# Routed experts: gate and up in five fp32r passes, the down product in plain fp32

**Profiler page.** The page is one execution under the profiler, slowest core; times in us unless marked ns, Lnnn a source line. Parts: engine busy times, 40 slices in busy tenths (PEclk is TensorE's granted clock), DMA queues, the critical chain, the costliest instruction groups (busy, mean ns, idle before and its releaser), DMA issues. The chain is left out here.

```text
span 745.0 us, 12134 instructions
## 1 busy us (share of the span) xinstructions
PE 649.9 (87%) x4512; PEld 616.3 (83%) x4512; DVE 344.0 (46%) x781; ACT 257.4 (35%) x495; POOL 215.2 (29%) x237
## 2 busy tenths in 40 slices
PE   6999998658999978997899978997961999999993
PEld 5979796458999868997799878995851999999992
DVE  3253324516210632015481358806995666666661
ACT  4532221047421836228432655214310222222220
POOL 0240412002621014200332004312433555555333
PEclk9999999889557977589957987567985999999998
DMA  8523414161100320005000040007100588887741
GB/s 301 163 80 112 117 32 127 51 156 29 44 1 1 67 43 1 1 0 106 1 0 0 15 92 0 0 0 221 54 20 18 123 213 215 213 213 215 201 111 12
DMA packets 28909, 62.77 MB, mean 84 GB/s; under 512 B 4452, under 2 KB 18468, under 8 KB 28868
## 3 DMA queue, kind: packets, MB, share of 16 engines
q1 hardware_dynamic: 24264, 58.71, 29.1%
q0 software_dynamic: 4608, 3.55, 3.1%
HBM read 51.62 MB, written 10.62 MB: 84 GB/s over the span
## 5 line engine op out<-in xcount | busy, mean ns | idle before, releaser
L1165 PE MATMUL bank<-xgm,wgm 128*128 128x144 f32 x384 | 82.4, 297 | 0.8 <-ACT xgm L1244 0.5
L1166 PE MATMUL bank<-xgr,wgr 128*128 128x144 f32 x384 | 80.0, 291 | 0.0
L877 POOL TENSOR_TENSOR pr<-pr,ri 72x288 f32<-72x288 f32 x32 | 21.2, 662 | 199.7 <-DVE ri L939 199.4
L736 PE MATMUL bank<-pt,vp 72*128 72x72 f32 x256 | 67.7, 359 | 5.8 <-ACT os L838 5.8
L737 PE MATMUL bank<-pt,vp 72*128 72x72 f32 x256 | 67.5, 358 | 0.0
L1165 PEld LDWEIGHTS bank<-xgm,wgm 128*128 128x128 f32 x384 | 61.0, 195 | 3.3 <-issue 1.2
L736 PEld LDWEIGHTS bank<-pt,vp 72*128 72x128 f32 x256 | 56.5, 272 | 6.9 <-ACT os L838 6.9
L1166 PEld LDWEIGHTS bank<-xgr,wgr 128*128 128x128 f32 x384 | 61.3, 194 | 0.0
L714 PE MATMUL bank<-km,qm 128*72 128x72 f32 x256 | 48.7, 290 | 13.0 <-DMA vp<-v_scratch 11.8
L1249 ACT ACTIVATE sl<-bank 128x288 f32<-128x288 f32 x48 | 19.7, 410 | 112.1 <-PE bank L1166 112.0
L737 PEld LDWEIGHTS bank<-pt,vp 72*128 72x128 f32 x256 | 56.5, 272 | 0.0
(11 more groups left out here) (199 smaller groups left out, 1839.6 us busy)
## 6 DMA issues: line engine op xcount, KB each, us to landing
wgm<-in_Wgu SPq DMA_DIRECT2D x16, 768.0 KB, 5.6
wd<-in_Wd SPq DMA_DIRECT2D x16, 576.0 KB
v_scratch<-vtok SPq DMA_DIRECT2D x12, 576.0 KB, 3.6
vp<-v_scratch SPq DMA_DIRECT2D x4, 1728.0 KB
wgr<-in_Wgu SPq DMA_DIRECT2D x16, 384.0 KB, 7.0
xraw<-in_xT SPq DMA_DIRECT2D x3, 864.0 KB, 7.3
vtok<-in_W SPq DMA_DIRECT2D x6, 384.0 KB, 6.4
x3Tm<-in_Wqp SPq DMA_DIRECT2D x6, 384.0 KB, 3.3
```

Of the source, the lines that this page charges most:

```text
L736: pe.matmul(B[6][:, cs], vp[:, v0:v0 + DM], pt[:, b % 2, cs], start=True, stop=True)
L1165: pe.matmul(o, wgm[u][:, f:f + 128], xgm[u][:, :], start=True, stop=False)
L1166: ins = pe.matmul(o, wgr[u][:, f:f + 128], xgr[u][:, :], start=False, stop=True)
```

**Timings so far.**

| what | before |
|---|---|
| median of 3 runs | 746.62 us |
| the profiled execution's own time | 747.73 us |
| its span, first to last instruction | 745.0 us |
| first gate/up matmul of the routed experts | at 575.70 us |
| 600 to 640 us: PE busy, clock, DMA | 40.00 of 40.00 us, 1.00, 207 GB/s |
| 680 to 720 us: PE busy, clock, DMA | 40.00 of 40.00 us, 1.00, 192 GB/s |
| 600 to 640 us: DVE busy, ACT busy | 25.13 us, 10.19 us |
| weights loaded for each expert | 768 + 384 KB gate/up, 576 KB down |
| issue to landing, 600 to 740 us, median | 4.9 us (768 KB), 6.5 us (384 KB behind it) |

**Computes.**

```python
scores = jax.nn.sigmoid(x @ gate_weight.T)
topk_score, topk_ids = jax.lax.top_k(scores.T, capacity)      # capacity 144
xg = x[topk_ids]                                              # [16, 144, 192]
gate = jax.nn.silu(jnp.einsum('ecd,efd->ecf', xg, Wg))
up = jnp.einsum('ecd,efd->ecf', xg, Wu)
out = jnp.einsum('ecf,edf->ecd', gate * up, Wd)
out = out * topk_score[..., None]
y = jnp.zeros((n, d), x.dtype).at[topk_ids.reshape(-1)].add(out.reshape(-1, d))
```

**Change tried.** Gate and up now take fp32r operands. ACT writes the high part of the main weight rows (gh), and of the rest rows into the upper half of gs; DVE subtracts to get the low part of the main rows (gl), and that of the rest rows into the lower half of gs. The tokens are split in the same way (xh, xl, and xs, xt with high and low halves stacked). Five matmuls replace two. The down product multiplies the fp32 activations by the fp32 weights in one matmul where there were three. The waits that let SyncE reload a buffer change too.

```diff
             wgm = [sb(f"wgm{u}", [DM, 2 * F_EXP]) for u in range(2)]
-            wgr = [sb(f"wgr{u}", [128, 2 * F_EXP]) for u in range(2)]
+            wgr = [sb(f"wgr{u}", [DR, 2 * F_EXP]) for u in range(2)]
+            gh = [sb(f"gh{u}", [DM, 2 * F_EXP], F32R) for u in range(2)]
+            gl = [sb(f"gl{u}", [DM, 2 * F_EXP], F32R) for u in range(2)]
+            gs = [sb(f"gs{u}", [128, 2 * F_EXP], F32R) for u in range(2)]
...
@@ sync
-                        sp.wait_ge(s_gu, (e - 2) * ITEMS + ITEMS)
+                        sp.wait_ge(s_gl, 2 * (e - 1))
                         load_gu(e, u)
-                        sp.wait_ge(s_wdl, e - 1)
+                        sp.wait_ge(s_y, e - 1)
                         load_d(e, u)
@@ tensor, gate_up
-                            pe.matmul(o, wgm[u][:, f:f + 128], xgm[u][:, :], start=True, stop=False)
-                            ins = pe.matmul(o, wgr[u][:, f:f + 128], xgr[u][:, :], start=False, stop=True)
+                            fs = slice(f, f + 128)
+                            pe.matmul(o, gh[u][:, fs], xh[u][:, :], start=True, stop=False)
+                            pe.matmul(o, gl[u][:, fs], xh[u][:, :], start=False, stop=False)
+                            pe.matmul(o, gh[u][:, fs], xl[u][:, :], start=False, stop=False)
+                            pe.matmul(o, gs[u][:, fs], xs[u][:, :], start=False, stop=False)
+                            ins = pe.matmul(o, gs[u][:, fs], xt[u][:, :], start=False, stop=True)
@@ tensor, down
-                        parts = [(a, w, k) for k in range(KF) for a, w in
-                                 ((ah[u], wdh[u]), (ah[u], wdl[u]), (al[u], wdh[u]))]
...
+                        for k in range(KF):
+                            if h == 0 and k == KF - 2:
+                                pe.wait_ge(s_prod, e * ITEMS + ITEMS)
+                            ins = pe.matmul(B[6 + u][0:HC, h * 256:h * 256 + D], act32[u][:, k, h * HC:(h + 1) * HC],
+                                            wd[u][:, k, :], start=(k == 0), stop=(k == KF - 1))
@@ tensor, turn
-                    pe.wait_ge(s_xga, e + 1)
-                    pe.wait_ge(s_xgd, e + 1)
-                    pe.wait_ge(s_wgu[u], 32 * i + 32)
+                    pe.wait_ge(s_xga, 3 * (e + 1))
+                    pe.wait_ge(s_xgd, 3 * (e + 1))
+                    pe.wait_ge(s_gl, 2 * (e + 1))
                     gate_up(e, u, 0)
@@ scalar, turn (main_high and rest_high copy 128x1536 and 64x1536)
-                    act.activation(wdh[u][:, :, :], wd[u][:, :, :], ACT.Copy).then_inc(s_wdh, 1)
+                    more = not isinstance(e, int) or e < E - 1
+                    if more:
+                        main_high(*((i + 1, 0) if u else (i, 1)))
                     silu(e, u, 0)
+                    if more:
+                        rest_high(1 - u)
                     silu(e, u, 1)
-                    if not isinstance(e, int) or e < E - 1:
-                        tokens_main(e + 1, 1 - u)
+                    if more:
+                        tokens_high(e + 1, 1 - u)
                     silu(e, u, 2)
@@ vector
+                def tokens_low(e, u):
+                    dve.wait_ge(s_xga, 3 * e + 1)
+                    dve.tensor_tensor(xl[u][:, :], B[5][:, 0:CAP], xh[u][:, :].bitcast(F32), ALU.subtract).then_inc(s_xgd, 1)
+                    dve.wait_ge(s_xga, 3 * e + 3)
+                    high = xs[u][0:DR, :].bitcast(F32)
+                    dve.tensor_tensor(xs[u][DR:128, :], B[4][DR:128, 0:CAP], high, ALU.subtract).then_inc(s_xgd, 1)
+                    dve.tensor_tensor(xt[u][0:DR, :], B[4][DR:128, 0:CAP], high, ALU.subtract).then_inc(s_xgd, 1)
+
+                def main_low(e, u):
+                    dve.wait_ge(s_gh, 2 * e + 1)
+                    dve.tensor_tensor(gl[u][:, :], wgm[u][:, :], gh[u][:, :].bitcast(F32), ALU.subtract).then_inc(s_gl, 1)
+
+                def rest_low(e, u):
+                    dve.wait_ge(s_gh, 2 * e + 2)
+                    dve.tensor_tensor(gs[u][DR:128, :], wgr[u][:, :], gs[u][0:DR, :].bitcast(F32),
+                                      ALU.subtract).then_inc(s_gl, 1)
...
@@ vector, turn (product is now one multiplication instead of multiply, copy, subtract)
                     product(e, u, 0)
-                    dve.wait_ge(s_wdh, e + 1)
-                    dve.tensor_tensor(wdl[u][:, :, :], wd[u][:, :, :], wdh[u][:, :, :].bitcast(F32),
-                                      ALU.subtract).then_inc(s_wdl, 1)
+                    if more:
+                        main_low(e + 1, 1 - u)
                     if not isinstance(e, int) or e > 0:
                         weighted(e - 1, 1 - u)
                     product(e, u, 1)
-                    if not isinstance(e, int) or e < E - 1:
-                        tokens_rest(e + 1, 1 - u)
+                    if more:
+                        rest_low(e + 1, 1 - u)
+                        tokens_low(e + 1, 1 - u)
                     product(e, u, 2)
```

More of the change, by code:

```diff
@@ L997, in vit_moe_kernel @@
             wgm = [sb(f"wgm{u}", [DM, 2 * F_EXP]) for u in range(2)]
-            wgr = [sb(f"wgr{u}", [128, 2 * F_EXP]) for u in range(2)]
+            wgr = [sb(f"wgr{u}", [DR, 2 * F_EXP]) for u in range(2)]
+            gh = [sb(f"gh{u}", [DM, 2 * F_EXP], F32R) for u in range(2)]
+            gl = [sb(f"gl{u}", [DM, 2 * F_EXP], F32R) for u in range(2)]
+            gs = [sb(f"gs{u}", [128, 2 * F_EXP], F32R) for u in range(2)]
             wd = [sb(f"wd{u}", [128, KF, D]) for u in range(2)]
             xg = sb("xg", [HC, E, 2, D])
-            xgm = [sb(f"xgm{u}", [DM, CAP]) for u in range(2)]
-            xgr = [sb(f"xgr{u}", [128, CAP]) for u in range(2)]
+            xh = [sb(f"xh{u}", [DM, CAP], F32R) for u in range(2)]
+            xl = [sb(f"xl{u}", [DM, CAP], F32R) for u in range(2)]
+            xs = [sb(f"xs{u}", [128, CAP], F32R) for u in range(2)]
+            xt = [sb(f"xt{u}", [128, CAP], F32R) for u in range(2)]
             sl = sb("sl", [128, 2, 2, CAP])
[L1004 to L1008, removed]
+            act32 = [sb(f"act32{u}", [128, KF, CAP]) for u in range(2)]
             ys = [sb(f"ys{u}", [HC, 2, D]) for u in range(2)]
@@ L1033, in vit_moe_kernel @@
             s_xgd = sem("s_xgd")
+            s_gh = sem("s_gh")
+            s_gl = sem("s_gl")
             s_gu = sem("s_gu")
@@ L1036, in vit_moe_kernel @@
             s_prod = sem("s_prod")
[L1037 to L1040, removed]
             s_y = sem("s_y")
@@ L1058, in load_gu @@
                     sp.dma_start(wgm[u][:, :], Wgu[ds(e, 1), 0:DM, :].rearrange("a p f -> (a p) f")).then_inc(s_wgu[u], 16)
-                    sp.dma_start(wgr[u][0:DR, :], Wgu[ds(e, 1), DM:D, :].rearrange("a p f -> (a p) f")).then_inc(s_wgu[u], 16)
+                    sp.dma_start(wgr[u][:, :], Wgu[ds(e, 1), DM:D, :].rearrange("a p f -> (a p) f")).then_inc(s_wgu[u], 16)
                 def load_d(e, u):
@@ L1106, in _ @@
                 pe.wait_ge(s_ws, 2 * 16)
-                pe.wait_ge(s_pad, 5)
+                pe.wait_ge(s_pad, 1)
                 gate_up_sh(0, 0)
@@ L1148, in turn_tokens @@
                     pe.wait_ge(s_gath[e], 32)
-                    wait(pe, s_xga, e)
-                    wait(pe, s_xgd, e)
+                    wait(pe, s_xga, 3 * e)
+                    wait(pe, s_xgd, 3 * e)
                     for h in range(2):
@@ L1170, in down @@
                     e = 2 * i + u
-                    pe.wait_ge(s_wdl, e + 1)
-                    pe.wait_ge(s_act, e * ITEMS + ITEMS - 1)
-                    if not isinstance(e, int) or e >= 2:
+                    pe.wait_ge(s_wd[u], 16 * i + 16)
+                    pe.wait_ge(s_prod, e * ITEMS + ITEMS - 1)
+                    if e >= 2:
                         pe.wait_ge(s_ys, 2 * e - 2)
                     for h in range(2):
-                        parts = [(a, w, k) for k in range(KF) for a, w in
-                                 ((ah[u], wdh[u]), (ah[u], wdl[u]), (al[u], wdh[u]))]
[L1179 to L1183, removed]
+                        for k in range(KF):
[3 more added lines that the diff above has]
+                                            wd[u][:, k, :], start=(k == 0), stop=(k == KF - 1))
                     ins.then_inc(s_y, 1)
@@ L1240, in _, with tokens_high @@
                 output_sh(NG - 1)
-                def tokens_main(e, u):
+                def tokens_high(e, u):
                     act.wait_ge(s_xgt, e + 1)
-                    act.activation(xgm[u][:, :], B[5][:, 0:CAP], ACT.Copy).then_inc(s_xga, 1)
+                    act.activation(xh[u][:, :], B[5][:, 0:CAP], ACT.Copy).then_inc(s_xga, 1)
+                    act.activation(xs[u][0:DR, :], B[4][DR:128, 0:CAP], ACT.Copy).then_inc(s_xga, 1)
+                    act.activation(xt[u][DR:128, :], B[4][DR:128, 0:CAP], ACT.Copy).then_inc(s_xga, 1)
                 def silu(e, u, n):
@@ L1250, in silu, with main_high, rest_high @@
```

(45 more changed lines are left out.)

**Outcome.** Change in run time: +10.9%.

The changed kernel takes 827.14 us, the median of 4 runs (824.59 to 832.40), against 746.59 us before: a ratio of 1.1085 with a 95% interval of 1.1025 to 1.1144. It is 80.5 us slower. The prediction was 763 us, with a range of 754 to 782, so the direction was right and the size far too small.

A forecast was written before the change was run, and what follows sets the result against it. TensorE's work bounds each 9.65 us turn; waiting for VectorE's low parts makes it 10.55, 0.9 longer. Over 15 turns 13.5 us, plus 0.8 at the start, gives 761; possible late loads make 763 us likeliest, range 754 to 782.

The forecast's parts named there:

- the gap: TensorE idle before the next expert's item 0, waiting for VectorE's late low parts: about 2.2 us a turn.
- The chain behind the gap: VectorE after item 1: product, rest weights' subtraction (1.80 us), three token subtractions; item 0 can start 3.85 us after item 1's end.
- The price of an fp32r item: Gate/up on TensorE: 20 fp32r matmuls, scaled by columns from the down product's 0.091 us each, make an item 1.37 us.
- the forecast of 8.4 us for TensorE alone: TensorE's own work in one expert's turn, with 0.3 us of transposes: 8.4 us, 1.25 less than before.
- the forecast of 727 us for a kernel whose turns have no gap: Strongest way to a faster kernel: VectorE's chain fits under item 2, turn 8.4 us, about 727 us; faster by over 0.3%: chance 0.08.
- The prediction's own sum for a turn: Each expert's turn: 1.37 + 3.96 + 1.37 + 3.85 = 10.55 us, 0.9 longer than before.
- The clock: Idle TensorE could also lose its full clock; no size given, it only widens the range upward.
- The start: Before expert 0, ahead of the turns: 0.8 us added.
- The late loads: Gate/up load queued behind a down load that waits for a down product: up to half a us a turn if late.
- The down product: On TensorE: 12 fp32 matmuls take 3.96 us where 36 fp32r matmuls took 3.29 us.

**Why the prediction was right in direction and wrong in size.**

**The main cause.** The change opens a gap of about 1.35 us in front of item 0 of each expert's turn from expert 2 on, and with five fp32r passes around it that gap also takes TensorE's clock from 2.4 to 1.2 GHz for some us of 13 turns out of 14. With the gap removed and all matmuls kept, by an earlier subtraction of the rest weights and an earlier gate/up load, the kernel took 780.6 us instead of 827.1: the pair is worth about 46 of the 80.5 us. The 14 gaps are 19 us. The one turn with a gap that kept its clock took 12.36 us, and the other twelve full turns with a gap 14.60 in the mean: 2.24 us for the clock, or 29 us in 13 turns. The rest of the loss, some 34 us, stays with TensorE always busy: longer items and a longer down product (1.21 us in each of 15 turns, 18 us), a clock that returns late at the start, and a later first gather.

**The chain behind the gap was forecast rightly.** The prediction said that VectorE's fixed order (product of item 1, rest weights, three token subtractions) lets item 0 start 3.85 us after item 1's end. In the changed kernel's trace it is 4.0 us in most turns (682.52 to 686.53 us) and 4.2 us in one where the product itself came late (666.65 to 670.85). The forecast 1.80 us of the rest weights' subtraction measured 1.75. This step made the direction right.

**The price of an fp32r item failed.** The prediction scaled the down product's 0.091 us a matmul by columns, so that 20 fp32r matmuls make a gate/up item of 1.37 us. The price came from matmuls with 72 stationary columns and was scaled by the moving columns alone, while a gate/up matmul has 128 stationary columns. Run by themselves in a row, fp32r matmuls of 144 moving columns start 0.111 us apart with 128 stationary columns and 0.067 us with 72: with 128 the weight load sets the pace. An item takes 2.23 us, more than the 1.98 us of the fp32 form that it replaced. So the forecast of 8.4 us for TensorE alone was wrong, and with it the forecast of 727 us for a kernel whose turns have no gap. The turn without a gap takes 10.83 us against 9.62 before, 1.21 us more in each, of which 0.46 belong to the down product. The longer item 2 also made the gap smaller than forecast (1.35 us, not 2.2), since it covers part of the chain. The prediction's own sum for a turn, 1.37 + 3.96 + 1.37 + 3.85, becomes 12.27 us with 2.23 for an item, close to the 12.36 us of the turn that kept its clock. But 2.6 us more than the 9.65 before in each of 15 turns make about 787 us, still 40 us short.

**The clock was named and not priced.** That idle TensorE could also lose its full clock only widened the range upward. Over four windows of 40 us from 640 to 800 us the granted clock averages 0.86 (0.83, 0.87, 0.88, 0.87), where it was 1.00. With 1.00 and 0.50 as the only levels, that is 28% of a 14.4 us turn, 4 us, at half clock, of which half is lost: 2 us for each turn. With 1.21 for the items and the down product and 1.35 for the gap this makes 4.6 of the measured 4.8 us (14.42 against 9.62).

That it takes both, gap and fp32r passes, is shown from three sides. The kernel before with a gap of 1.2 us kept 1.00 and lost only the gap (763.4 us). The changed kernel without the gap kept 1.00 once it had reached it (780.6 us). The changed kernel with its gap, waits and loads but with two fp32 matmuls in place of the five fp32r ones kept 1.00 with gaps of 1.58 to 2.54 us (795.0 us). The first theory, that such a gap alone takes the clock, fell with the first of these.

**The start was forecast at 0.8 us.** Only the three token subtractions were counted. From the indices to the first transposes it took 12.0 us instead of 4.9. In the kernel without the gap, where it was 11.3 us, keeping back the load of expert 2, which ran ahead of the gather's transfers, gave 3.5 us again; GpSimd's first operation and its first gather issue took 2.9 us longer beside VectorE's weight subtractions. Turns 0 and 1 took 9.3 us more, as the clock stayed at half through the first fp32r items; about 2.4 of these are the longer items and down products.

**The late loads were a minor term.** The forecast allowed up to half a us a turn. ScalarE did wait 43.1 us for the gate/up load from 600 to 760 us, but in time that it had to spare: 13 of the 14 gaps in front of item 0 are 1.34 or 1.35 us. Only in the turn at 670.85 us, where that load kept ScalarE idle for 7.24 us, was the gap 1.53 us, so late loads cost some 0.2 us in all. With fp32 matmuls in the same frame, where turns are shorter, two of thirteen turns were some 0.9 us longer.

**The down product.** Forecast at 3.96 instead of 3.29 us, it measured 3.90 us. Changed alone it cost 0.46 us a turn and 6.1 us in all (750.8 us).

What stays open is which property of the fp32r items matters to the clock, and why it stayed behind one gap of the same 1.34 us; the runs only show which mixtures keep it. The earlier subtraction and the earlier load that closed the gap were not tried one without the other; that item 0 waited last for the token subtractions, not for a load, speaks for the subtraction.

**What to carry to other kernels.**

Price a matmul by both of its operands: before cutting a product into more passes, look for a row with the same stationary width, since with 128 stationary columns an fp32r pass cost the same here, 0.111 and 0.112 us, whether it streamed 144 columns or 192. When a change opens a gap on a TensorE that had none, price the clock as well as the gap, and look for the levels on both sides of it. Move operand preparation so that its last part lies a whole item ahead of its use: here one subtraction moved ahead by an item, with the gate/up load issued ahead of the down load, gave back 46 of 80 us.

**What the runs showed of the hardware that was not expected.**

- At half clock, 17 us of fully busy fp32r matmuls (128 stationary, 144 moving columns) did not bring the clock back; it returned only after the fp32 down product had begun at 598.21 us, between 601 and 603 us. In the kernel before, the fp32 items brought it back after 5.2 us (575.70 to about 580.9 us). At full clock, 75 us of fp32r matmuls of several widths in a row, with 80 of this shape among them, kept it.
- Gaps of 1.58 to 2.54 us left the clock at 1.00 with fp32 items; gaps of 1.34 to 1.53 us took it behind 13 of 14 with fp32r items.
- The fp32r matmuls of 144 columns took 0.067 us from start to start with 32 stationary columns as with 72, and 0.111 us with 128, while the mean length of one in the trace only went from 228 to 274 ns: the length of a single matmul in the trace is no price, the distance between starts is.
- A GpSimd multiplication of one element took 1.76 us instead of 0.18 beside VectorE's subtraction, and the first gather's issue 2.45 us instead of 1.17 (the next one, with no subtraction beside it, 0.96).
